# Routing weights carried in a 513th column, accumulating gathers, and a reordered last stage in a two-layer MoE kernel

## What was changed

Three things are changed together.

- The scattered rows have 513 columns (`xrows`). The last one holds half the routing weight; ACT copies it from the loaded rows into `wcol` (`weigh`), and DVE uses it where the constant 0.5 stood, so that `yslots` holds weighted rows. The scatter goes through all first choices, then all second ones, with the column rewritten between.
- `x` is added to `yshared` in DRAM during the expert stage by four accumulating DMAs (`add_x`). In the last stage both gathers of a tile add straight into `x1`, the first four steps ahead of the second; `combine` is gone, and the loads of `yshared` are five larger ones.
- In the last stage PE's up products come first in a step, the down products two tiles late (`hqT` has two buffers), the output three tiles late. `mix`, the rounding of the hidden rows (`quantise`), `tanh` and a square change places; some small operations go to POOL.

```diff
@@ scatter, POOL
-                        t, k = n // TOPK, n % TOPK
+                        k, t = n // NT, n % NT
+                        h = t // HALF
+                        if k and t % HALF == 0:
+                            pool.wait_ge(s[f"scattered{h}"], 16 * HALF)
+                            pool.tensor_scalar(tok[:, t:t + HALF, C], weight[:, 1, t:t + HALF], HIDDEN, None,
+                                               ALU.mult).then_inc(s["column"], 1)
+                            pool.wait_ge(s["column"], 2 + h)
...
@@ expert stage, POOL, ACT, DVE
+                def add_x(b):
+                    wait(pool, s["x_added"], 16 * b)
+                    pool.dma_start(yshared[TT * b:TT * (b + 1)].rearrange("t p c -> p t c"),
+                                   x[TT * b:TT * (b + 1)].rearrange("t p c -> p t c"), accum_op=ALU.add).then_inc(s["x_added"], 16)
...
+                def weigh(i, q):
+                    act.wait_ge(s["x_turned"], i + 1)
+                    act.activation(wcol[:, q:q + 1], rows_in[:, q, C:ROW], ACT.Copy).then_inc(s["weighed"], 1)
...
                         a_hi(i + 1, 1 - p, not is_first(i))
+                        weigh(i + 1, (part + 1) % NROWS)
...
-                    dve.scalar_tensor_tensor(out=hid[:, 0:F], in0=gatev[:], scalar=0.5, in1=ps_3[:, p, 0:F],
+                    dve.scalar_tensor_tensor(out=hid[:, 0:F], in0=gatev[:], scalar=wcol[:, q:q + 1], in1=ps_3[:, p, 0:F],
@@ last stage, SP
+            loads = [(0, 1), (1, 2), (2, 4), (4, 8), (8, NT)]
...
-                for t in range(RING):
-                    base(t)
-                sp.dma_start(lng_sb[:], lng.to_broadcast([P, INNER])).then_inc(s["rows_in"], 16)
-                sp.dma_start(lnb_sb[:], lnb.to_broadcast([P, INNER])).then_inc(s["rows_in"], 16)
+                base(0)
+                base(1)
                 sp.wait_ge(s["filled"], 1)
                 for r in (0, 32, 64):
                     sp.dma_start(braw[r:r + 1], b1).then_inc(s["b_in"], 16)
+                base(2)
+                sp.dma_start(lng_sb[:], lng.to_broadcast([P, INNER])).then_inc(s["rows_in"], 16)
+                sp.dma_start(lnb_sb[:], lnb.to_broadcast([P, INNER])).then_inc(s["rows_in"], 16)
+                base(3)
+                sp.wait_ge(s["gathered11"], 16)
+                base(4)
@@ last stage, POOL
+                def gather(t, k):
+                    for n, (a, _) in enumerate(loads):
+                        if t == a and k == 0:
+                            pool.wait_ge(s[f"base_in{n}"], 16)
+                    if k:
+                        pool.wait_ge(s[f"gathered0{t % RING}"], 16 * (t // RING + 1))
+                    wait(pool, s[f"gathered{k}{t % RING}"], 16 * (t // RING))
+                    pool.indirect_dma_start(x1[:, t], None, yslots, bass.IndirectOffsetOnAxis(
+                        ap=slot[:, k, t:t + 1], axis=0), compute_op=ALU.add).then_inc(s[f"gathered{k}{t % RING}"], 16)
...
+                    if there(t + LEAD + 6):
+                        gather(t + LEAD + 6, 0)
                     if there(t + LEAD + 2):
-                        gather(t + LEAD + 2)
+                        gather(t + LEAD + 2, 1)
...
                     if there(g) and g % 2:
                         v = slice(*groups[group_of[g]])
-                        pool.wait_ge(s["ms1"], group_of[g] + 1)
+                        pool.wait_ge(s["sq1"], g + 1)
+                        pool.tensor_scalar(ms1[:, v], ssq[:, v], 1.0 / C, EPS, ALU.mult, ALU.add).then_inc(s["mean"], 1)
...
```

More of the change, by code:

```diff
@@ L28 @@
 SLOTS = NBLK * P
+ROW = C + 1
 PIECE = 1024
@@ L34 @@
 ROUND16 = 1536.0
+HIDDEN = 0.5
 TINY = 1e-5 * EPS ** 0.5
@@ L291, in build @@
             (hh, hl), _ = place(Ch, [("hh", [P, SFT, T], F32R), ("hl", [P, SFT, T], F32R)])
-            stage = at("stage", [P, 4, SF], F32, D + 8 * C * 4)
-            zero = at("zero", [P, C], F32, D + (NT - 1) * C * 4)
+            stage = at("stage", [P, 4, SF], F32, D + 8 * ROW * 4)
+            zero = at("zero", [P, ROW], F32, D + (NT - 2) * ROW * 4 + 8)
             CLEAR = 5
-            raw = at("raw", [P, 2, PIECE], F32, D + 2 * TT * C * 4)
-            junk2 = at("junk2", [P, PIECE], BF16, D + 3 * TT * C * 4)
+            HALF = NT // 2
+            raw = at("raw", [P, 2, PIECE], F32, D + 2 * TT * ROW * 4)
+            junk2 = at("junk2", [P, PIECE], BF16, D + 3 * TT * ROW * 4 + 16)
             tables, tend = place(W, [
@@ L439, in _ @@
                 scatter(3 * (SFT - 2) + 8, NT * TOPK)
-                pool.wait_ge(s["scattered"], 16 * NT * TOPK)
+                for h in range(2):
+                    pool.wait_ge(s[f"scattered{h}"], 16 * HALF * TOPK)
             @block.scalar
@@ L848, in split @@
                         pool.tensor_tensor(buffer(wdl, n, j)[0:r], rawd[0:r, j], f32(buffer(wdh, n, j)[0:r]), ALU.subtract).then_inc(s["pool_lo"], 1)
+                def add_x(b):
+                    wait(pool, s["x_added"], 16 * b)
+                    pool.dma_start(yshared[TT * b:TT * (b + 1)].rearrange("t p c -> p t c"),
+                                   x[TT * b:TT * (b + 1)].rearrange("t p c -> p t c"), accum_op=ALU.add).then_inc(s["x_added"], 16)
                 split(0, 0)
-                with pool.Fori(1, NBLK) as i:
-                    when_fresh(pool, i, turn, split)
+                for p in range(2):
+                    pool.wait_ge(shared_out[p], 16 * NT // 2)
+                at_block = [1, 9, 17, 25, 33, NBLK]
+                for b in range(B + 1):
+                    with pool.Fori(at_block[b], at_block[b + 1]) as i:
+                        when_fresh(pool, i, turn, split)
+                    if b < B:
+                        add_x(b)
+                pool.wait_ge(s["x_added"], 16 * B)
             @block.scalar
@@ L938, in _ @@
                 a_hi(0, 0, False)
+                weigh(0, 0)
                 split_up(0, 0)
@@ L957, in b_lo, with hidden @@
                     dve.tensor_tensor(bl[:, p], ps_h[:, 0:FT], f32(bh[:, p]), ALU.subtract).then_inc(s["b_lo"], 1)
-                def hidden(i, p):
+                def hidden(i, p, q):
                     dve.wait_ge(s["tanh"], i + 1)
@@ L1037, in body @@
                     early(u, pu, part)
-                    hidden(i, p)
+                    hidden(i, p, part)
                     if not is_first(i):
@@ L1191, in _ @@
                     sp.dma_start(braw[r:r + 1], b1).then_inc(s["b_in"], 16)
+                base(2)
[4 more added lines that the diff above has]
+                base(4)
                 for t in range(FIRST, LAST + 1):
[L1193 to L1196, removed]
+                    if there(t - 3):
+                        store(t - 3)
                 for p in range(2):
@@ L1245, in turned_half @@
                     act.wait_ge(s["h_turned"], 2 * t + h + 1)
-                    wait(act, s["down_done"], t)
+                    wait(act, s["down_done"], t - 1)
                     n = IK // 2
-                    act.activation(hqT[:, h * n:(h + 1) * n], ps_k[:], ACT.Copy, bias=-ROUND16).then_inc(s["hqT"], 1)
+                    act.activation(hqT[:, t % 2, h * n:(h + 1) * n], ps_k[:], ACT.Copy, bias=-ROUND16).then_inc(s["hqT"], 1)
                 def step(t):
@@ L1255, in step @@
                         p = t % 2
[L1256 to L1265, removed]
                         act.wait_ge(s["silu2"], t + 1)
@@ L1288, in step @@
                         act.activation(xq[:], z1[:, (t + 2) % RING], ACT.Copy, bias=ROUND16, scale=col(quant1, t + 2)).then_inc(s["xq"], 1)
+                    if there(t - 1):
+                        turned_half(t - 1, 0)
                     if there(t + LEAD):
-                        act.wait_ge(s["summed"], 2 * (t + LEAD) + 2)
+                        act.wait_ge(s[f"gathered1{(t + LEAD) % RING}"], 16 * ((t + LEAD) // RING + 1))
                         wait(act, s["z1"], 2 * (t + LEAD) - 3)
                         act.activation(sig[:, (t + LEAD) % 2], x1[:, t + LEAD], ACT.Tanh, scale=0.5).then_inc(s["sigx"], 1)
-                    if there(t - 1):
-                        turned_half(t - 1, 1)
+                    if there(t + 1):
+                        q = (t + 1) % 2
+                        act.wait_ge(s["up_done"], t + 2)
+                        wait(act, s["hq"], t)
+                        wait(act, s["sq"], t)
+                        act.activation(hid5[:, q], ps_i[:], ACT.Tanh, scale=col(halfalpha, t + 1)).then_inc(s["tanh"], 1)
                     if there(t + 2):
@@ L1299, in step @@
                         act.activation(arow[:, t % 2], ps_a, ACT.Copy).then_inc(s["xqT"], 1)
+                    if there(t - 1):
+                        turned_half(t - 1, 1)
+                    if there(t):
+                        act.wait_ge(s["normed"], t + 1)
+                        act.activation(junk[:, 1], hid5[:, t % 2], ACT.Square, accum_out=col(hsum, t)).then_inc(s["sq"], 1)
                 steps(step)
@@ L1304, in _ @@
```

(66 more changed lines are left out.)

83 lines of the change are left out of this document (38 added, 45 removed).

## The program it belongs to

```
x = x + ffn0(wkv(x, k, k, w0, u0, cond))     # 16 experts, top 2, and one shared expert
x = x + ffn1(wkv(x, k, k, w1, u1, cond))     # ternary weights, 512 -> 2048 -> 512

ffn0(t):  scores = softmax(t @ gate.T); weights, indices = top_k(scores, 2)
          y = sum over e of swiglu(t, w1[e], w3[e], w2[e]) * w_e   # w_e: routing weight or 0
          return y + swiglu(t, sw1, sw3, sw2)
ffn1(t):  h = gelu(silu(bitlinear(t, W1, b1)))
          return bitlinear(layer_norm(h), W2, b2)
bitlinear: rms norm and 8-bit rounding of each row, weights rounded to -1, 0, 1, then matmul + bias
```

## Where the time went without the edit

| What | Value |
|---|---|
| median of 3 runs | 1119.1 us (1116.66 to 1121.54) |
| profiled execution, its own time | 1120.05 us |
| span of the profiled execution | 1118.3 us |
| PE busy | 799.5 us (71%) |
| DVE busy | 917.1 us (82%) |
| ACT busy | 525.4 us (47%) |
| POOL busy | 452.7 us (40%) |

### One profiled run, no edit

One profiled execution on the slowest core, in us unless ns is written; L12 is line 12 of the kernel. 1 busy time (PEld: TensorE's weight loads), 2 busy tenths in 40 slices (PEclk: granted clock), 3 DMA queues, 4 the chain that ended last, 5 costly groups with the idle time before them and its releaser, 6 DMA issues. The chain is left out here.

```text
span 1118.3 us, 15391 instructions
## 1 busy us (share of the span) xinstructions
PE 799.5 (71%) x3948; PEld 610.0 (55%) x3949; DVE 917.1 (82%) x971; ACT 525.4 (47%) x858; POOL 452.7 (40%) x352
## 2 busy tenths in 40 slices
PE   1018859778999589949849769889834667678765
PEld 1017637557676477849749658778722333333332
DVE  6999994986831189989989979999926999999885
ACT  3335533323211344543534525454314888888884
POOL 3863313413257442453271554464044444552210
PEclk9999879889999899978969869999956799998998
DMA  3327662320034835544553555564157344431111
GB/s 119 99 78 240 231 216 76 132 85 1 20 123 170 281 118 173 192 130 165 185 157 134 176 169 166 169 211 157 39 191 185 74 97 103 104 91 42 38 38 38
DMA packets 66217, 145.81 MB, mean 130 GB/s; under 512 B 7731, under 2 KB 7731, under 8 KB 65907
## 3 DMA queue, kind: packets, MB, share of 16 engines
q1 hardware_dynamic: 56438, 120.02, 32.2%
q0 software_dynamic: 9728, 25.17, 8.8%
HBM read 103.75 MB, written 41.42 MB: 130 GB/s over the span
## 5 line engine op out<-in xcount | busy, mean ns | idle before, releaser
L1081 PE MATMUL ps<-wuh,ah 128*128 x376 | 138.1, 367 | 68.6 <-POOL wul L844 65.0
L844 POOL TENSOR_TENSOR wul<-rawu,wuh 128x704 f32 (+1 forms) x64 | 117.1, 1859 | 124.0 <-ACT wuh L887 124.0
L1081 PE MATMUL ps<-wul,ah 128*128 x376 | 131.2, 349 | 0.0
L1081 PE MATMUL ps<-wuh,al 128*128 x376 | 131.0, 348 | 0.0
L1081 PEld LDWEIGHTS ps<-wuh,ah 128*128 128x128 f32 x376 | 79.5, 211 | 78.8 <-issue 78.6
L848 POOL TENSOR_TENSOR wdl<-rawd,wdh 128x512 f32 (+3 forms) x48 | 68.5, 1454 | 95.1 <-ACT wdh L895 95.1
L1411 PE MATMUL ps_i<-wq,xqT 128*128 128x512 bf16 x256 | 76.1, 464 | 35.8 <-DVE pre L1358 34.7
L917 ACT ACTIVATE gatev<-ps 128x352 f32<-128x352 f32 x47 | 21.6, 460 | 130.5 <-DVE piece L1008 59.3
L1081 PEld LDWEIGHTS ps<-wul,ah 128*128 128x128 f32 x376 | 79.6, 212 | 0.1
L648 PE MATMUL ps_u<-xh,s13h 128*128 128x512 f32 (+1 forms) x192 | 79.6, 415 | 0.0
L1081 PEld LDWEIGHTS ps<-wuh,al 128*128 128x128 f32 x376 | 79.4, 211 | 0.0
(11 more groups left out here) (214 smaller groups left out, 2400.6 us busy)
## 6 DMA issues: line engine op xcount, KB each, us to landing
rawu<-w SPq DMA_DIRECT2D x64, 352.0 KB, 4.1
rows_in<-xslots SPq DMA_DIRECT2D x47, 256.0 KB, 3.5
yslots<-y_sb SPq DMA_DIRECT2D x47, 256.0 KB, 2.4
xslots<-zero SPq DMA_DIRECT2D x9, 1280.0 KB, 6.9
k_in<-kT SPq DMA_DIRECT2D x32, 256.0 KB, 3.0
raw<-wp SPq DMA_DIRECT2D x16, 512.0 KB, 4.7
rawd<-w SPq DMA_DIRECT2D x32, 256.0 KB, 4.4
piece<-wp SPq DMA_DIRECT2D x16, 512.0 KB, 5.2
```

The source lines that it names most:

```text
L844: pool.tensor_tensor(buffer(wul, n, j), rawu[:, j], f32(buffer(wuh, n, j)), ALU.subtract).then_inc(s["pool_lo"], 1)
L1081: last = pe.matmul(ps[:, p, 0:F], l_[:, p, c], r_, start=(c == 0 and k == 0), stop=(c == CK - 1 and k == 2))
```

## Timing with the edit

The edit cost 1.8% of the run time.

The changed kernel takes 1141.93 us (1138.4 to 1143.03, 4 runs) against 1120.32 us (1116.66 to 1125.72, 4 runs) of the kernel before on the same chip. The ratio is 1.0183 [1.0135, 1.0232]: it is slower, by 1.35 to 2.32%. The profiled execution took 1141.7 us, its span is 1140.0 us against 1118.3.

A forecast was written before the change was run, and what follows sets the result against it. DVE was taken as the last stage's limit, with the new order tying a loop through ACT. The terms 1119 + 6 - 1 + 6 + 3 gave 1133 us, shaded to 1130, range 1102 to 1145.

The forecast's parts named there:

- a slip in the sum: Last four tiles winning about 2 us each and the tail giving back about 5 were entered as -1 together.
- Start of the last stage: POOL blocks on the load of tiles 8 to 15 ahead of a gather and the first rstd: +6 us.
- The loop in the tiles: Last stage: DVE from pre to the late mix, then ACT to tanh and the next pre: 15.6 to 16 us.
- the tiles' term: Last stage: the twelve tiles with a mix lose about 0.5 us each: +6 us.
- The last four: Last four tiles of the last stage, without a mix: win about 2 us each.
- The tail: End of the last stage: down products two tiles late give back about 5 us.
- Routing and expert stages: ACT's extra copy and 4 MB of added DMA cost perhaps +3 us, mostly hidden behind DVE.
- The rival: Last stage: ACT's square and tanh don't wait on mix; twelve tiles save DVE's 1.8 us; about 1095 us; faster 0.28.

## Review

### Why the prediction was right, and where its sum was wrong

The kernel was forecast at 1130 us (1102 to 1145), slower with a chance of 0.55, and took 1141.9 us against 1120.3, a ratio of 1.0183 [1.0135, 1.0232]. Direction and range held. The terms did not. The forecast saw the loss in the tiles and in the start alike; the tiles got faster, and the start and the stages ahead of it lost far more than was charged. Against the forecast's own terms (+12 us, with a slip in the sum mended) the tiles came out some 15 us lower and the start and earlier stages 25 us higher. That the total came within some 12 us of the forecast is luck.

**The main cause is the start of the last stage.** From the beginning of that stage to the first gelu product 65.8 us pass instead of 43.1: +22.7 us, more than the whole loss of 21.7. With nothing changed but the order of the loads that SP issues (all of `yshared` ahead of the layer norm's two broadcasts, and the last load not held back) this stretch fell to 49.2 us and the kernel to 1127.3 us, a ratio of 1.0063 [1.004, 1.0087]. So 16.6 of the 22.7 us are the order of the loads.

Point by point:

- *Start of the last stage, put at +6, measured +22.7.* The prediction named a mechanism that exists: POOL stands in front of the load of tiles 8 to 15, ahead of a gather and of the first `rstd`. That stand is 10.9 us, and with the wait alone taken out the stretch fell by 10.3 us. It was mis-sized, and two terms were missing. The load of tiles 4 to 7 came to stand behind 2 MB of broadcasts and landed after 14.4 us; ahead of them it landed after 8.1, and the stretch fell by another 6.3 us. The 6.1 us that are left are not split by a run. The accumulating gathers take 1.84 us each on POOL: the fourteen ahead of the first `rstd` make 25.8 us, where the kernel before had ten plain gathers and five loads there, by their durations and gaps an estimated 18.3 us. With the loads first, one gather also took 11.2 us to land. POOL works in the order of the code, so its gathers and stands add up in front of the small operation that the up products need.
- *The loop in the tiles, put at 15.6 to 16 us, measured 14.4 and 15.2 in turn.* The mechanism was right: the chain runs from `pre` through DVE to `mix`, over ACT's square, rounding, copy and tanh, back to `pre`. The size was not. DVE's part is 10.56 us where a pair's row scales are inverted (1044.10 to 1054.66), just as summed, but 9.72 us in every other tile (1029.71 to 1039.43), where the sum had charged these small operations too. ACT's part, summed from durations as 5.1 us, takes 4.7 from start to start: `xq` has a duration of 0.71 us and 0.61 us of the chain.
- *So the sign of the tiles' term was wrong.* The twelve tiles with a `mix` were put at about +0.5 us each, +6 together; their eleven steps from tile to tile came out at -10.4 us together (169.1 to 158.7). Half of that are the first two steps, which take 11.8 and 13.7 us instead of 15.4; the others take 14.8 each. The last four were put at -8 us and gave -6.2 (57.2 to 51.0). Together -16.6 us.
- *The loop did cost what it held back.* With the tanh moved ahead of the square alone, the tile fell from 14.70 to 14.39 us only: a second loop, of nearly the same length, ran through PE's turns, down products and up products, which stand in one queue, and the kernel gained nothing (1146.0 us). With the down products moved ahead too, the tile takes 13.27 us, DVE alone is the limit, and the kernel takes 1127.35 us (1.0063 [1.0037, 1.0089]). That is 15 us that the new order had left in the tiles.
- *The tail, put at about +5, measured +4.1.* Right, though the sum carried -8 and +5 as -1, a slip of 2 us. Two attempts to win it back by order alone made it 32.3 and 30.5 us instead of 29.7, since one buffer of the down products' sums ties the output of one tile to the products of the next; with both orders changed for the last two tiles, and the faster tiles ahead of them, it took 27.0 and 28.3 us in two runs; the faster tiles alone had it at 28.9.
- *Routing and expert stages, put at +3, measured +11.5 us ahead of the last stage:* 4.4 in the first stage, 2.7 up to the expert stage and 4.4 in it. A column as DVE's scalar costs 60 ns in each of 47 instructions. Without the added DMA the expert stage took 451.0 us instead of 454.9, without the weights 452.5; runs that leave the stage alone scatter from 452.0 to 455.8, so the parts aren't settled. The first stage's part is open: rows of 2052 bytes clear more slowly (11.4 us instead of 6.9 for a piece), but a clear that landed in 8.4 us did not shorten the stage. The last row of the first stage comes at 290.0 us in the one trace of the kernel before and at 293.3 to 296.7 in the traces with the change's clears, so the loss there lies outside the scatter of those traces.

The sum is 4.4 + 2.7 + 4.4 + 22.7 - 16.6 + 4.1 = 21.7 us, the difference of the spans. The rival, that ACT's square and tanh do not wait for the late `mix`, is answered by the chain: they do, and DVE idles 12 us ahead of nine `pre` for the tanh.

The Trainium skill says in "Perfetto Trace Analysis", section "Optimizing Scalar/DVE Operations", that the latency of an instruction in a profile holds a part that overlaps with the next one. The trace agrees with 0.71 us against 0.61 for `xq`: there, durations added along a queue come out too long.

The Trainium skill says in "DMA: Bandwidth & Descriptors", section "Issuing engines are not separate DMA queues", that transfers of all issuing engines share the same DMA engines and interleave. This agrees with a gather of POOL that took 11.2 us beside SP's loads and broadcasts, where the median of the changed kernel's gathers is 5.1.

A version with the loads first, the first `rstd` ahead of most gathers, the tanh and down products early, and down products and output first in the last two tiles takes 1102.55 us, 0.9842 [0.9809, 0.9874] of the kernel before. So with its start, its two loops and its tail in another order the change is a gain of 1.6%. Whether such an order would make the kernel before faster too was not run.

### What to carry to other kernels

In a software pipeline, read the start apart from the tile: list what stands in each in-order queue ahead of the first instruction that the rest needs, with each load's landing behind what was sent before it: here a load that was held back cost 10.3 us, and one sent behind 2 MB of broadcasts 6.3. Close the loops across engines on paper from start to start, not from durations, and look for the second-longest one: opening the longest won 0.3 us of 14.7, opening both 1.4. After such a change take the stretches one by one, as a whole time near the forecast can hide two wrong terms.

### What was not expected of the hardware

- An accumulating gather takes POOL 1.54 us and 0.30 to the next; the plain ones at the start of the last stage of the kernel before took about 1.0 (1.00 and 0.95) and the same 0.30.
- Clearing the same bytes of the first stage in six larger transfers at other places of it made the expert stage begin some 12 us later (393.5 us against 381.6, between two runs that differ else in the last stage alone). Which transfer had to wait for them was not followed up.
- Clearing in rows of 2052 bytes took 11.4 us where rows of 2048 took 6.9 for nearly the same amount, and pieces of 3572 bytes 8.4. Whether it is the length or where the rows begin was not told apart.
